# Two heads per partition tile: score matmuls on 64-row halves in the three attention cores with a row maximum

### Which function is being tuned?

```python
q, k, v = split(h)                            # (B, 16, 1024, 8) each
s = einsum('bhqd,bhkd->bhqk', q, k) * scale   # + mask in a0 and a1 (and b0)
p = softmax(s)                                # a1: clip, max, exp, a floor, two divisions
x = x + einsum('bhqk,bhkd->bhqd', p, v) @ Wo
```

### What was edited?

In the layers with a maximum, tiles Q and K hold two heads each column range: heads 0 and 1 on partitions 0 to 63, heads 2 and 3 on 64 to 127, with the 48 rows and, right behind them, the three rows of the maximum. A rows matmul contracts 48 partitions of a half, an `st` matmul 51. Row blocks come in pairs (heads 0 and 2, or 1 and 3), which take two of the three slots at once, each with its own semaphore step; the mask matmuls of a diagonal pair follow both. The `st` matmuls of a step go in the order of heads 0, 2, 1, 3. The columns of the projection weights are permuted on the host so that heads leave the preparation in the new order. A unit is loaded with 18 transfers for 12, the maxima with 6 for 3, a block is stored with 6 for 2. The zeroing of Q and K and the memset of the ones in K go from ScalarE and GpSimd in these layers; the ones are written once by 8 transfers.

```diff
+def heads_of(pr):
+    return pr, HG // 2 + pr
+
+def rows_of_head(j, rows):
+    h = j // (HG // 2)
+    return slice(HALF * h, HALF * h + rows), j % (HG // 2)
...
+    HEAD_OF = (0, 2, 1, 3) if needs_max else (0, 1, 2, 3)
+    SLOTS = {"rows": 2, "maxima": 1, "output": 1, "split": 0}
...
-            def rows_of(slot, ring, b):
-
-                j, qt, half, width, diagonal = b
-                mm = pe.matmul(slot[:, 0:width], A["Q"][ring][0:M_ROW, j, qt * P:(qt + 1) * P],
-                               A["K"][ring][0:M_ROW, j, half * BW:half * BW + width], start=True, stop=not diagonal)
+            def rows_of(slots, ring, b):
+
+                pr, qt, half, width, diagonal = b
+                for slot, j in zip(slots, heads_of(pr)):
+                    at, free = rows_of_head(j, QK_ROWS)
+                    mm = pe.matmul(slot[:, 0:width], A["Q"][ring][at, free, qt * P:(qt + 1) * P],
+                                   A["K"][ring][at, free, half * BW:half * BW + width], start=True, stop=not diagonal)
+                    if not diagonal:
+                        mm.then_inc(row_full, 1)
                 if diagonal:
-                    mm = pe.matmul(slot[:, width - P:width], C["ident16"][:, :], C["mask16"][:, :], start=False, stop=True)
-                return mm
+                    for slot in slots:
+                        pe.matmul(slot[:, width - P:width], C["ident16"][:, :], C["mask16"][:, :], start=False, stop=True).then_inc(row_full, 1)
...
-                            for j in range(AT_ONCE * part, AT_ONCE * (part + 1)):
-                                mm = pe.matmul(st[x % ST][:, j % AT_ONCE, q0:BW], A["K"][q][:, j, kt * P:(kt + 1) * P],
-                                               A["Q"][q][:, j, qb * BW + q0:(qb + 1) * BW], start=True, stop=True)
+                            for a in range(AT_ONCE):
+                                j = HEAD_OF[AT_ONCE * part + a]
+                                at, free = (slice(0, P), j) if latent else rows_of_head(j, QK_ROWS + MAX_ROWS)
+                                mm = pe.matmul(st[x % ST][:, a, q0:BW], A["K"][q][at, free, kt * P:(kt + 1) * P],
+                                               A["Q"][q][at, free, qb * BW + q0:(qb + 1) * BW], start=True, stop=True)
...
-                            pe.wait_ge(row_read, PRO + USES * u + before_in_ring(k, USES, RS) + RS + 1)
+                            last = k + SLOTS[kind] - 1
+                            pe.wait_ge(row_read, PRO + USES * u + max(before_in_ring(x, USES, RS) for x in range(k, last + 1)) + RS + 1)
                             slot = row[k % RS]
```

More of the change, by code:

```diff
@@ L45 @@
 R_ROW = 64
-M_ROW = 96
+HALF = 64
+QK_ROWS = D * NTERM
+MAX_ROWS = 3
 SPLIT_AHEAD, MAXIMA_AHEAD = 16000, 8500
@@ L109, in row_blocks_of @@
     out = []
-    for j in range(HG):
+    for pr in range(HG // 2):
         for qt in range(KT):
@@ L114, in row_blocks_of @@
                 width = min(BW, keys - BW * half)
-                out.append((j, qt, half, width, causal and BW * half + width == keys))
+                out.append((pr, qt, half, width, causal and BW * half + width == keys))
     return out
+def heads_of(pr):
[3 more added lines that the diff above has]
+    return slice(HALF * h, HALF * h + rows), j % (HG // 2)
 def before_in_ring(x, uses, slots):
@@ L245, in attention_prepare @@
         dve_chain, pads_ready, zeros_ready = sem("dve_chain"), sem("pads_ready"), sem("zeros_ready")
+        if not latent:
+            ones = sb("ones_rows", [MAX_ROWS, HG // 2, S], BF16)
+            ones_ready, ones_stored = sem("ones_ready"), sem("ones_stored")
         turned_ready = {n: sem("turned_" + n) for n in roped}
         w_ready = sem("w_ready")
-        stores = [("q", "q", 0, P, G), ("k", "k", 0, P, G)]
+        stores = []
         if latent:
-            stores += [("qr", "r", 0, H * D // 2, G), ("kr", "r", H * D // 2, D // 2, 1)]
-        store_done = 16 * len(stores)
+            stores = [("ql", "q", 0, P, G), ("kl", "k", 0, P, G), ("qr", "r", 0, H * D // 2, G), ("kr", "r", H * D // 2, D // 2, 1)]
+        store_done = 16 * (len(stores) if latent else 6)
         block = ctx.enter_context(nc.Block())
@@ L263, in _ @@
                 sp.sem_inc(stored[p], store_done)
+            if not latent:
+                sp.wait_ge(ones_ready, 1)
+                for b in range(RING_Q):
+                    for h in range(2):
+                        at = HALF * h + QK_ROWS
+                        sp.dma_start(A["K"][b][at:at + MAX_ROWS, :, :], ones[:, :, :]).then_inc(ones_stored, 16)
             with sp.Fori(0, NB // 2) as i:
                 for p in range(2):
+                    if not latent:
+                        for name in "qk":
+                            sp.wait_ge(third_ready[name], 2 * i + p + 2)
+                            for c in range(3):
+                                sp.dma_start(
+                                    scratch[name][ds(i * G, G), :, c, :, :, p * BW:(p + 1) * BW].rearrange("u h d r n -> (u h) (d r) n"),
+                                    pieces[name][:, p, c, :]).then_inc(stored[p], 16)
                     for dst, name, first, rows, entries in stores:
@@ L272, in _ @@
                 sp.wait_ge(stored[p], store_done * (NB // 2 + 1))
+            if not latent:
+                sp.wait_ge(ones_stored, 16 * 2 * RING_Q)
         @block.tensor
@@ L324, in _ @@
         def _(act):
[L326 to L329, removed]
+            if latent:
+                for b in range(RING_Q):
+                    zeros = A["K"][b][:, :, :].rearrange("p j n -> p (j n)").bitcast(F32).rearrange("p (k n) -> p k n", n=P)
+                    nc.scalar.activation(zeros, C["ident"][:, :].unsqueeze(1).broadcast_to([P, HG * S // 2 // P, P]), ACT.Copy, scale=0.0).then_inc(zeros_ready, 1)
             act.wait_ge(w_ready, 16 * len(w["loads"]))
@@ L451, in _ @@
                 pool.sem_inc(full_ready[name], 1)
+            if not latent:
+                nc.gpsimd.memset(ones[:, :, :], 1.0).then_inc(ones_ready, 1)
             nc.gpsimd.memset(A["VR"][:, UNITS, :, :], 0.0)
-            for b in range(RING_Q):
-                nc.gpsimd.memset(A["Q"][b][:, :, :].bitcast(I32), 0)
+            if latent:
+                for b in range(RING_Q):
+                    nc.gpsimd.memset(A["Q"][b][:, :, :].bitcast(I32), 0)
             for b in range(2):
@@ L460, in _ @@
             pool.wait_ge(pads_ready, 1)
[L461 to L465, removed]
+            if latent:
+                pool.wait_ge(zeros_ready, RING_Q)
             for b in range(2):
@@ L468, in _ @@
             last.then_inc(pads_ready, 1)
-            pool.wait_ge(pads_ready, 3)
+            pool.wait_ge(pads_ready, 2)
             if suffix:
@@ L586, in attention_core @@
         before += [("maxima", None)] + [("rows", (1, b)) for b in early[SPLITS:]]
-    PRO = sum(kind != "split" for kind, _ in before)
-    USES = sum(kind != "split" for step in beside for part in step for kind, _ in part)
+    PRO = sum(SLOTS[kind] for kind, _ in before)
+    inside = [kind for step in beside for part in step for kind, _ in part]
+    USES = sum(SLOTS[kind] for kind in inside)
     if needs_max:
-        MAX_PRO = [kind for kind, _ in before if kind != "split"].index("maxima")
-        MAX_USE = [kind for step in beside for part in step for kind, _ in part if kind != "split"].index("maxima")
+        MAX_PRO = sum(SLOTS[kind] for kind in [kind for kind, _ in before][:[kind for kind, _ in before].index("maxima")])
+        MAX_USE = sum(SLOTS[kind] for kind in inside[:inside.index("maxima")])
     EXP0, TRI0, CLIP0 = GROUPS * (LAG + 1), LAG, LAG + 1
@@ L625, in attention_core @@
         stand_in, stand_in_prob = sem("stand_in"), sem("stand_in_prob")
-        NLOAD = 2 * NTERM * (2 if latent else 1)
+        NLOAD = 4 * NTERM if latent else 2 * (NTERM + 3)
+        M_LOAD = 16 * 2 * MAX_ROWS
         def over_units(eng, body):
@@ L649, in _, with load_halves @@
             for par in range(2):
-                sp.sem_inc(m_loaded[par], 48)
+                sp.sem_inc(m_loaded[par], M_LOAD)
+            def load_halves(u, q):
+                at = ds(u, 1)
+                for h in range(2):
+                    for first, count in ((0, 3), (3, 2), (5, 1)):
+                        r0 = HALF * h + D * first
+                        sp.dma_start(A["K"][q][r0:r0 + D * count, :, :],
+                                     scratch["k"][at, h, 0:count, :, :, :].rearrange("u c d r n -> (u c d) r n")).then_inc(loaded[q], 16)
+                    for t in range(NTERM):
+                        r0 = HALF * h + D * t
+                        sp.dma_start(A["Q"][q][r0:r0 + D, :, :],
+                                     scratch["q"][at, h, Q_TERMS[t], :, :, :].rearrange("u d r n -> (u d) r n")).then_inc(loaded[q], 16)
             def load(u, q, batch):
+                if not latent:
+                    load_halves(u, q)
+                    return
```

(71 more changed lines are left out.)

### What does the profiler show before the change?

One profiled execution on the slowest core, in us unless ns is written; L12 is line 12 of the kernel. 1 busy time (PEld: TensorE's weight loads), 2 busy tenths in 40 slices (PEclk: granted clock), 3 DMA queues, 4 the chain that ended last, 5 costly groups with the idle time before them and its releaser, 6 DMA issues. The chain is left out here.

```text
span 4885.5 us, 83923 instructions
## 1 busy us (share of the span) xinstructions
PE 4029.5 (82%) x21805; PEld 1994.8 (41%) x21805; DVE 3784.4 (77%) x7100; ACT 2369.2 (48%) x4338; POOL 1656.5 (34%) x1496
## 2 busy tenths in 40 slices
PE   3999967956995895899982699966999999639998
PEld 1434335731223662343332466631322223226665
DVE  5877778754556875777777799976888878869998
ACT  3566633446882343366650244431767667404443
POOL 2111115742222674011112377761000000117777
PEclk8999988978997998799985799986999999859999
DMA  3111110013330002112111000002111010100000
GB/s 93 28 24 26 29 25 0 0 58 80 52 58 24 1 1 62 30 24 29 27 17 39 1 1 0 1 32 57 16 17 20 15 22 15 34 13 1 0 0 18
DMA packets 87903, 120.97 MB, mean 25 GB/s; under 512 B 20686, under 2 KB 53876, under 8 KB 86036
## 3 DMA queue, kind: packets, MB, share of 16 engines
q1 hardware_dynamic: 87128, 116.24, 12.0%
q0 software_dynamic: 384, 0.08, 0.0%
HBM read 86.08 MB, written 32.30 MB: 24 GB/s over the span
## 5 line engine op out<-in xcount | busy, mean ns | idle before, releaser
L1564 POOL TENSOR_TENSOR f_low<-f_hs,f_high 128x512 fp32r<-128x512 f32 x832 | 1078.4, 1296 | 504.9 <-DVE f_high L1531 504.9
L890 DVE TENSOR_REDUCE a_halfmax<-a_row 128x1 f32<-128x512 f32 (+2 forms) x1676 | 842.3, 550 | 312.3 <-PE a_row L753 183.9
L871 ACT ACTIVATE b_prob<-b_st 128x512 f32<-128x512 f32 (+3 forms) x1408 | 821.1, 660 | 378.6 <-PE b_st L820 373.5
L1512 ACT ACTIVATE f_h<-f_psH,f_b 128x512 f32<-128x512 f32 x832 | 573.2, 689 | 800.9 <-PE f_psH L78 782.3
L1531 DVE CAST f_high<-f_hs 128x512 fp32r<-128x512 f32 x832 | 847.4, 1019 | 0.0
L871 ACT ACTIVATE a_prob<-a_st 128x512 f32<-128x512 f32 (+3 forms) x1536 | 640.3, 494 | 412.1 <-PE a_st L820 407.3
L890 DVE TENSOR_REDUCE b_halfmax<-b_row 128x1 f32<-128x512 f32 x1106 | 694.8, 683 | 170.8 <-PE b_row L750 156.4
L1545 DVE TENSOR_TENSOR f_hs<-f_h,f_psS 128x512 f32<-128x512 f32 x832 | 563.3, 677 | 103.1 <-ACT f_h L1512 97.3
L750 PE MATMUL a_row<-a_K,a_Q 96*128 96x512 bf16 (+2 forms) x1676 | 527.6, 350 | 64.2 <-issue 37.8
L820 PE MATMUL b_st<-b_Q,b_K 128*128 128x512 bf16 (+3 forms) x1792 | 531.3, 361 | 57.9 <-ACT b_prob L871 26.3
L733 POOL TENSOR_SCALAR_AFFINE_SELECT a_prob<-a_prob 128x512 f32<-128x512 f32 x256 | 162.4, 634 | 995.2 <-ACT a_prob L871 995.2
(11 more groups left out here) (340 smaller groups left out, 4824.3 us busy)
## 6 DMA issues: line engine op xcount, KB each, us to landing
a_Q<-scratch_q SPq DMA_DIRECT2D x216, 64.0 KB
a_K<-scratch_k SPq DMA_DIRECT2D x216, 64.0 KB
b_Q<-scratch_q SPq DMA_DIRECT2D x216, 64.0 KB
b_K<-scratch_k SPq DMA_DIRECT2D x216, 64.0 KB
f_stage<-in_f_W SPq DMA_DIRECT2D x4, 2304.0 KB, 9.2
scratch_q<-a_piecesq SPq DMA_DIRECT2D x16, 384.0 KB, 2.9
scratch_k<-a_piecesk SPq DMA_DIRECT2D x16, 384.0 KB, 3.3
scratch_q<-b_piecesq SPq DMA_DIRECT2D x16, 384.0 KB, 2.9
```

Of the source, the lines that this page charges most:

```text
L871: nc.scalar.activation(prob[:, s % RING_P, AT_ONCE * part:AT_ONCE * (part + 1), q0:BW], st[x % ST][:, :, q0:BW], ACT.Exp, scale=scale).the ...
L890: return nc.vector.tensor_reduce(halfmax[:, ring % 2, j, qt, half:half + 1], slot[:, 0:width], AX_X, ALU.max)
L1512: nc.scalar.activation(h[:, k % RA, :], psH[k % 2][:, :], fn, bias=w["b1"][:, k:k + 1]).then_inc(h_ready, 1)
L1564: nc.gpsimd.tensor_tensor(low[:, k % RH, :], hs[:, k % RA, :], high[:, k % RH, :].bitcast(F32), ALU.subtract).then_inc(low_ready, 1)
```

### How long did it take before?

| | us |
|---|---|
| time, median of 3 runs | 4895.76 |
| span of the profiled execution | 4885.5 |
| TensorE (PE) busy | 4029.5 (82%) |
| VectorE (DVE) busy | 3784.4 (77%) |
| ScalarE (ACT) busy | 2369.2 (48%) |
| GpSimd (POOL) busy | 1656.5 (34%) |

### Faster or slower?

Run time went up by 6.3%.

The changed kernel takes 5201.55 us (median of 4 runs, 5178.50 to 5218.49) against 4895.76 us: 1.0627 times as long (95% interval 1.0609 to 1.0644), 306 us more. The profiled execution has a span of 5194.6 us, 309 us more than before.

The account below looks back on a forecast made before the run. The prediction took TensorE as the bound before and VectorE as the floor after the change. Savings of 100 us (causal units), 64 (b1) and 10 (memsets) took 4896 to about 4722 us; it predicted 4725, between 4620 and 4860.

Parts of the forecast that it names:

- TensorE sets the pace of the three cores before the change: In the cores that change, TensorE is busy 97 of 100 us, VectorE 79 (causal) and 85 (b1).
- Two 512-column matmuls on different halves overlap: On TensorE, two bfloat16 matmuls on different row halves run side by side; one costs 0.22 us start to start.
- This takes 7.9 us off a causal unit and up to 3.8 us come back at the masks: Causal unit on TensorE: halving 36 + 36 widths saves 7.9 us; mode changes at 16 diagonal pairs return up to 3.8.
- Three slots taken in pairs leave little room: Causal unit, between VectorE and TensorE: VectorE's floor is 25 us, and paired slots put the unit at 28.5 us.
- The full clock would stay: TensorE in the changed cores: busy times were taken at full clock, and no term was given for a lower clock.
- b1 at 45 us a unit, VectorE being the floor: In b1 TensorE falls by 14 us but VectorE needs 42; a unit of 45 us saves 64 us in all.
- Some 10 us from fewer memsets: Ahead of the cores, fewer memsets may give some 10 us more.
- The way to slower: Row pairs do not overlap in the array while mode changes around masks cost 120 us: about 5010 us; slower at 0.15.

### Why was the prediction wrong?

The prediction was 4725 us, 4620 to 4860, and faster at 0.82; measured were 5201.55 us. The main cause is in two parts, and each makes the kernel slower by itself. Taking the three row slots two at a time, alone and on the whole array, brought 254 us (5144.25 against 4890.32). Putting scores and row blocks on 64-row halves lowered TensorE's clock: the time at 1.2 GHz (low clock) in the 15 units after the first of each of the three cores went from 62 to 696 us together, and the halves without the pairs took 5572.38 us.

In the causal cores of the changed kernel the clock weighs more. A unit with 6.8 us of low clock takes 37.5 us, one with 27.1 takes 44.1 and one with 37.6 takes 47.8, so about 0.33 us are lost for each us of low clock. The four runs of the changed kernel agree: the fastest, 5178.50 us, had a mean clock of 0.841, and the slowest, 5218.49 us, had 0.830, which comes to some 127 us more of low clock, for 40 us of time. Low clock in the causal cores grew from 41 to 569 us, which makes about 170 us of the 283 us that they lost, an estimate. The rest, some 110 us in 30 units, is 3.6 us in a unit, near the 4.2 us of the pairs alone. What is in that rest (waits for slots, mode changes, less what working side by side gives back) was not separated.

Step by step:

- TensorE sets the pace of the three cores before the change. That was right: 97.6 (a0) and 97.3 (b1) of 100 us busy at a clock of 1.00.
- Two 512-column matmuls on different halves overlap. Right: they take 0.23 us together. The Trainium skill, "TensorE: Matmul & The Clock Gate", in "Part 3: Packing small matmuls — row/col tiling", says that matmuls on different row tiles of the array run concurrently; the trace agrees.
- This takes 7.9 us off a causal unit and up to 3.8 us come back at the masks. The price of the masks was not what failed. Of the 24 row pairs of a causal unit 16 are diagonal, four of each width; over the four widths a pair went from 1.60 to 1.82 us, 0.9 us more in a unit. By the prediction's own terms these pairs had 2.2 us to save (10 widths at 0.22 us) and up to 3.8 to pay, 1.6 us more. The Trainium skill, "TensorEngine Tiling (Array Packing)", in "Key Properties", says that a change of tiling mode drains the engine; a run of the kernel before with its row blocks on 48 rows for 96, beside scores on the whole array, shows 0.10 us for each change, so the trace agrees.
- "Three slots taken in pairs leave little room", priced into a causal unit of 28.5 us, 3.5 us above VectorE's 25. This is the first step that failed: the coupling was named and its price was far too small. With pairs of slots alone, where TensorE's work was unchanged, a causal unit went from 31.4 to 35.6 us and one of b1 from 48.5 to 53.3. In the changed kernel TensorE stands 0.56 us in each step of b1 for VectorE, and the scores for ScalarE are behind that wait.
- The full clock would stay. This was assumed without a word, and is the second step that failed. The windows of the kernel before had 1.00 and gave no reason to doubt it, but the change altered what each matmul occupies. In the changed kernel the causal cores were at 1.2 GHz for 569 of 1266 us. In the kernel before with row blocks and scores all moved to the lower half, TensorE was busy 62.06 of 62.06 us in a causal unit and ran at 1.2 GHz.
- b1 at 45 us a unit, VectorE being the floor. VectorE did set the pace there, but the size was off: 46.9 us at full clock for 48.5 before. The low clock, 127 us for 21, took that gain back (a unit with 6.8 us of it took 49.5 us), and the 15 units went from 748.0 to 759.2 us.
- Some 10 us from fewer memsets. Not seen: the first copy of V in a0 came at 90 us, before at 84.
- The way to slower was said to be pairs that don't overlap, ending at 5010 us. The outcome lay on that side for other reasons: they overlap, and the kernel is slower all the same.

What stays open: why halves with single blocks keep the clock in b1 (47.2 us a unit, at 1.00) and lose it in the causal cores. Low clock in b1 was 1357 us with no matmuls side by side and 48 to 255 us in the five kernels with some or many, but not in the order of how many: with single blocks 16% of the row and score matmuls start within 0.06 us of the one before and low clock is 48 us, in the changed kernel it is 47% and 127 us. Open too is why issuing the row matmuls twice didn't bring the clock back in the causal cores, and why leaving the masks out lowered it further (505 + 549 us for 261 + 308). Each run was a single execution; the time of the changed kernel varied by 40 us between four, so differences of that size, such as the 49 us of the run without masks, are not read as effects.

### What carries over to other kernels?

A shorter matmul is no gain if its results must be handed over in larger lumps: count how many blocks the reader can have waiting before and after, and price the wait of an in-order engine together with all that stands behind it. When a change alters which part of the array a matmul occupies, put the granted clock among the terms of the sum; here a packing that halved the time of two matmuls was outweighed by the low clock and the waits for slots. Compare units with the same low clock before judging any other change. Mixing row heights cost a mode change of 0.10 us at every border here, so keep neighbours in one mode.

### What did the runs show of the hardware?

- TensorE ran at 1.2 GHz for every unit of the three cores while it was busy 62.06 of 62.06 us (a causal unit) and 88.94 of 89.47 us (one of b1), all its bfloat16 score matmuls being on 48 or 51 rows of one half. The same schedule with 96 and 128 rows, the rows added holding zeros, ran at 2.4 GHz.
- Short stands did not cost the clock: with pairs of slots on the whole array TensorE was busy 31.25 of 35.61 us, no stand being longer than 0.57 us, and kept 1.00. Longer ones did: in a0 of the kernel before it stood 4.59, 3.34 and 3.16 us, and within or just behind each of these stands the clock fell for 6.8 us.
- In the changed kernel the clock also fell without a long stand. At 424.3 us in a0 it fell for 6.8 us, and in the 8 us before TensorE worked through blocks of 128 to 512 columns with their masks and never stood longer than 0.46 us.
- A change between 128-row and 48-row matmuls adds 0.10 us to a start-to-start distance of 0.22 us, and contracting 48 rows for 96 alone made the kernel 382 us slower.
- A us at the low clock costs about a third of a us: units of the changed kernel took 37.5 us with 6.8 us of it and 47.8 us with 37.6, and with single blocks 48.3 us with 34.6 and 55.4 us with 55.4. Work that followed the clock alone would lose half a us. Why it is less stays open.
